# Whole score units copied by ScalarE, two adds moved to VectorE, indirect stores in one run

## The chip, the cores and the metric

The kernel runs on one core of one Trainium2 chip. Its engines are TensorE (PE in the profile; PEld is its weight load), VectorE (DVE), ScalarE (ACT), GpSimd (POOL) and SyncE (SP, which issues transfers). The metric is the device time of one execution, in microseconds (us).

## What is computed

One decoder layer on x of shape (4, 1024, 256), float32: a bidirectional linear attention with 16 heads of width 16, a cross attention to 154 context rows, and a mixture of 8 experts with two experts per token. The change lies in the first of the three. Cut to what matters:

```python
dxprev = 0.5 * (left + right) - x                 # x is layer-normed here
xk = x + dxprev * (time_maa_k + mk)               # likewise xw, xv, xr, xg
r, k, v = xr @ W_r.T, xk @ W_k.T, xv @ W_v.T
g = silu(xg @ W_g.T)
w = -exp(time_decay + tanh(xw @ time_decay_w1) @ time_decay_w2)
cs = cumsum(w); cf, cb = clipped differences of cs to its middle
A_f = einsum('bhik,bhjk->bhij', r * exp(cf), k * exp(-cf))
A_b = einsum('bhik,bhjk->bhij', r * exp(-cb), k * exp(cb))
A = where(lower, A_f, A_b)                        # lower: i >= j
y = einsum('bhij,bhjk->bhik', A, v)               # then group norm, * g, @ W_o.T
```

Every token's two experts are then chosen; `entry` (token number and gate) is stored to a table in memory at the slot that a rank among the tokens gives.

## The kernel before

The four batches run one after the other (`each_batch`), then eight experts. Each engine has its own instruction list, written out by hand; semaphores join them. Nothing is planned by a compiler: an instruction waits for its semaphores, and everything behind it on its engine waits too.

PSUM is cut into three units of 128x1024 float32 (two PSUM banks each) and two single banks. The steps that use a unit take the three in turn, in the order that `unit_order` writes out; TensorE fills a unit when the step three places earlier has been drained (`unit_is_free`), and `unit_drained` is counted up by the instruction that reads it last.

Head of a batch. For each of the five mixed inputs (W, V, K, R, G) TensorE makes the mixing product (`mixing`), VectorE scales it by dx (`scale`), and x is added: for W by VectorE (L1075, one 128x2048 add), for V, K, R, G by GpSimd (`mix`, L1299, two halves of 128x1024). TensorE's products for K, R and G wait for that add (`mixed_stream`, `stream`). VectorE's list in `batch` is: scale K, two scans (L1085), clipping (L1089 to L1093), scale R, multiply k twice per half (L1098, L1099), scale G, multiply q (L1104, L1105), and so on. In batches two to four GpSimd also stores the previous batch's `entry` rows to the table, with 16 indirect transfers (`scatter`, L1292): eight ahead of the K add, eight ahead of the R add. The slots come from VectorE's `slots`, which needs the `rank8` product (L1245); the gates (`gates`, L999 on) stand ahead of it.

Score steps. Each batch has 16 steps: two halves of the channels (c), eight token tiles (t). In step n TensorE fills two units, Af and Ab, named for the two halves of the eight heads; each holds the backward scores (d = 1) and the forward scores (d = 0) of four heads. ScalarE copies the backward half of a unit, 128x512, to SBUF (`a_half`, L881); VectorE overwrites it with the forward half where `lower` says so, by a predicated copy straight from the unit (L1151), and this frees the unit. Two steps later TensorE multiplies the result with the values (`values`, L624). ScalarE's list in the loop also holds, in steps 0 to 3, the widening of q for the second half (`widen`, L844), and later copies of finished output banks (L822), squares (L867) and roots (L873, L892) for the group norm, whose products `var0` and `rs0` take two more places among the units in the second half. VectorE's list holds the reciprocals (L1132, L1155) and the gating (`gated`, three passes).

## Time and profile before

| | |
|---|---|
| time, median of 3 runs | 1292.96 us (1287.75 to 1293.5) |
| the profiled execution's own time | 1291.77 us |
| its span | 1290.0 us |
| TensorE busy (matmul) | 996.8 us, 77% of the span |
| VectorE busy | 661.4 us, 51% |
| ScalarE busy | 455.0 us, 35% |
| GpSimd busy | 424.1 us, 33% |
| TensorE's granted clock, mean | 0.878 of full speed |

The attention batches take the first 836 us of the span, the experts the rest. A share of busy time is a mean over stages with different limits; what a change is worth in a stage is read from the waits in that stage. In a row of waits the engine that stands is named first, then the one that released it. In a timeline a row is one instruction, or a run of like ones (xN); in brackets stands how long the engine had been idle before it, and what ended that.

### The profile page before, as it was taken

The page shows a single profiled execution, that of the slowest core. Times are in us where ns is not written, and L with a number is a line of the kernel's source. Part 1 is how long each engine was busy: PE and PEld are TensorE (multiplying, and loading weights), DVE is VectorE, ACT ScalarE, POOL GpSimd, SP SyncE. Part 2 cuts the span into 40 slices and gives each one's busy share as a digit, 9 for nine tenths or more (in the row PEclk, how much of TensorE's full clock was granted, in tenths as well). Part 3 has the DMA queues.
Part 4 walks back from the last instruction along what each step waited for, and adds up shares of the span by engine and source line. Part 5 has one row for each costly group of instructions (what it writes and reads, how often), then busy time and mean ns, then how long its engine had stood idle before and what let it go on. Part 6 is the DMA issues. An engine that isn't in the chain of part 4 may idle for free. (4 is left out here: it accounts for less than half of the span.)

```text
span 1290.0 us, 21004 instructions
## 1 busy us (share of the span) xinstructions
PE 996.8 (77%) x8723; PEld 757.8 (59%) x8723; DVE 661.4 (51%) x1270; ACT 455.0 (35%) x662; POOL 424.1 (33%) x323
## 2 busy tenths in 40 slices
PE   4877787677778686778687776028999999999985
PEld 3445565344566344466345465016988988889875
DVE  5854578634577744578844564123334434434341
ACT  2345341335341334432324431025345245254340
POOL 2410011720010640011650010567765656655223
PEclk9998888887897797898798897559999999999998
DMA  6000011000011000011000001041524424335112
GB/s 198 1 1 2 21 38 66 1 2 2 21 38 66 1 1 2 2 58 66 1 1 2 2 20 66 7 149 42 130 43 90 108 57 99 61 91 112 17 17 34
DMA packets 48932, 55.94 MB, mean 43 GB/s; under 512 B 7633, under 2 KB 44486, under 8 KB 48710
## 3 DMA queue, kind: packets, MB, share of 16 engines
q1 hardware_dynamic: 32454, 37.67, 9.3%
q0 software_dynamic: 16384, 16.92, 7.9%
q8 instruction: 70, 1.15, 0.4%
q14 instruction: 24, 0.20, 0.1%
HBM read 36.49 MB, written 18.09 MB: 42 GB/s over the span
## 5 line engine op out<-in xcount | busy, mean ns | idle before, releaser
L1446 PE MATMUL unit<-dn_hi,hid_hi 128*128 128x256 f32 x512 | 151.1, 295 | 21.1 <-issue 21.1
L1448 PE MATMUL unit<-dn_hi,hid_lo 128*128 128x256 f32 x512 | 149.3, 292 | 0.0
L1447 PE MATMUL unit<-dn_lo,hid_hi 128*128 128x256 f32 x512 | 148.9, 291 | 0.0
L1430 POOL DMA_INDIRECT out<-added,now_dest x64 | 112.5, 1759 | 98.1 <-DVE added L1563 81.8
L1580 DVE TENSOR_TENSOR hid_lo<-wide,hid_hi 128x1024 fp32r<-128x1024 f32 x64 | 78.3, 1225 | 107.3 <-ACT hid_hi L1514 107.3
L428 PE MATMUL unit<-mixed,mat_t 128*128 128x512 f32 x192 | 97.8, 671 | 34.9 <-POOL mixed L1299 32.5
L1446 PEld LDWEIGHTS unit<-dn_hi,hid_hi 128*128 128x128 f32 x512 | 102.8, 201 | 23.0 <-issue 23.0
L1318 POOL MEMSET kf<- 128x1024 f32 x4 | 4.4, 1092 | 326.0 <-PE bank L624 326.0
L1513 ACT ACTIVATE wide<-unit 128x1024 f32<-128x1024 f32 x64 | 65.8, 1028 | 123.9 <-PE unit L1448 118.6
L1446 PE MATMUL unit<-rows_hi,up_hi 128*128 128x512 f32 x256 | 101.2, 395 | 5.3 <-ACT hid_hi L1514 3.8
L1447 PEld LDWEIGHTS unit<-dn_lo,hid_hi 128*128 128x128 f32 x512 | 102.8, 201 | 0.0
L1448 PEld LDWEIGHTS unit<-dn_hi,hid_lo 128*128 128x128 f32 x512 | 102.3, 200 | 0.0
L1447 PE MATMUL unit<-rows_lo,up_hi 128*128 128x512 f32 x256 | 101.0, 394 | 0.0
L1448 PE MATMUL unit<-rows_hi,up_lo 128*128 128x512 f32 x256 | 100.8, 394 | 0.0
L1299 POOL TENSOR_TENSOR mixed<-mixed,xt 128x1024 f32<-128x1024 f32 x32 | 70.8, 2239 | 87.0 <-DVE mixed L1066 86.9
L428 PEld LDWEIGHTS unit<-mixed,mat_t 128*128 128x128 f32 x192 | 40.7, 217 | 88.6 <-issue 51.7
L1563 DVE TENSOR_SCALAR added<-unit,now_gate 128x256 f32<-128x256 f32 x64 | 28.0, 479 | 122.0 <-PE unit L1448 122.0
L1151 DVE COPY_PREDICATED mixed<-lower,unit 128x512 f32<-128x512 int32 x88 | 58.9, 721 | 60.5 <-ACT mixed L881 60.5
L1292 POOL DMA_INDIRECT table<-entry,slot_u x64 | 73.4, 1147 | 48.0 <-DVE slot_u L1033 30.1
L1283 POOL TENSOR_TENSOR rstd<-var,half_power 128x4 f32<-128x4 f32 x24 | 27.2, 1132 | 188.0 <-DVE var L968 188.0
L1412 POOL DMA_INDIRECT cell<-table,now_at x64 | 65.4, 1022 | 59.8 <-DMA out<-added,now_dest 29.4
L1417 POOL DMA_INDIRECT rows<-tokens,row x64 | 65.9, 1029 | 50.3 <-DVE row L1536 32.9
(237 smaller groups left out, 2048.0 us busy)
## 6 DMA issues: line engine op xcount, KB each, us to landing
up_stage<-w_gate SPq DMA_DIRECT2D x8, 1024.0 KB, 5.7
dn_stage<-w_down SPq DMA_DIRECT2D x8, 1024.0 KB, 9.8
x_in<-x SPq DMA_DIRECT2D x4, 1024.0 KB, 5.5
out<-xb SPq DMA_DIRECT2D x4, 1024.0 KB, 4.4
tokens<-xn SPq DMA_DIRECT2D x4, 1024.0 KB, 4.5
decay<-mask SPq DMA_DIRECT2D x4, 616.0 KB, 4.3
q_wide<-mats SPq DMA_DIRECT2D x8, 256.0 KB, 6.8
out<-v_pad SPq DMA_DIRECT2D x1, 1024.0 KB, 7.2
```

Of the source, the lines that this page charges most:

```text
L428: mm = pe.matmul(o[:, a:z], lhs[c], rhs[c][:, a:z], start=c == 0, stop=c == len(lhs) - 1)
L1151: dve.copy_predicated(a_half(n, h), lower[:].unsqueeze(1).unsqueeze(1).broadcast_to([P, 2, 2, P]), score_half(u, 0)).then_inc(drains(b, f" ...
L1292: pool.indirect_dma_start(table, bass.IndirectOffsetOnAxis(slot_u[:, t, k:k + 1], 0), entry[:, t, k, :], None).then_inc(scattered, 16)
L1299: pool.tensor_tensor(m, m, xt[:, :, 1 + i * 512:1 + (i + 1) * 512], ALU.add).then_inc(mixed_ready, 1)
L1412: pool.indirect_dma_start(cell[:, t, :], None, table, bass.IndirectOffsetOnAxis(now_at[:, t:t + 1], 0)).then_inc(cell_loaded, 16)
L1417: pool.indirect_dma_start(rows[k][:, t, :], None, tokens, bass.IndirectOffsetOnAxis(row[k][:, t:t + 1], 0)).then_inc(rows_loaded[t // 2], 16)
L1430: pool.indirect_dma_start(out, bass.IndirectOffsetOnAxis(now_dest[k][:, t:t + 1], 0), added[k][:, t, :], None, compute_op=ALU.add).then_in ...
L1446: pe.matmul(o, lh, rh, start=i == 0, stop=False)
L1447: pe.matmul(o, lh, rl, start=False, stop=False)
L1448: mm = pe.matmul(o, ll, rh, start=False, stop=i == n - 1)
L1513: act.activation(wide[f % 2][:], unit[f % 2][:], ACT.Gelu).then_inc(gelu_ready, 1)
L1580: dve.tensor_tensor(hid_lo[:, f, :], wide[f % 2][:], hid_hi[:, f, :], ALU.subtract).then_inc(hid_ready, 1)
```

## The change

Five edits go together.

1. ScalarE copies a whole unit (128x1024, both directions) to SBUF and this frees the unit. VectorE's predicated copy then chooses the direction inside SBUF and counts a new semaphore `chosen`, for which the value products wait. Each of the three buffers for a step is now a whole pair: `whole` (where the chosen halves were) and a new tensor `part`.
2. The widening of q for the second half stands ahead of the score steps on ScalarE.
3. The adds of x for K and R are made by VectorE, as one 128x2048 add each, behind a drain: K after the scans, R after its scaling. GpSimd keeps V and G.
4. GpSimd's 16 indirect stores stand in one run, between its V add and its G add.
5. VectorE makes the rank product (`rank8`) ahead of the gates.

```diff
--- before.py
+++ after.py
@@ -203,7 +203,8 @@
         mixed_k = sb("mixed", [P, 2, NC * S])
         mixed = [mixed_k[:, i].rearrange("p (c s) -> p c s", c=NC) for i in range(2)]
         y = mixed[0]
-        a_t = [mixed[1][:, i].rearrange("p (h i) -> p h i", h=HC) for i in range(2)] + [xt2[:, 1].rearrange("p (h i) -> p h i", h=HC)]
+        whole = [mixed[1][:, i] for i in range(2)] + [xt2[:, 1]]
+        part = [sb(f"scores{i}", [P, 1024]) for i in range(3)]
         k_tok = mixed_k[:].rearrange("p a (t d) -> p a t d", d=D)
 
         t5 = sb("t5", [P, 5, S // 4])
@@ -261,9 +262,9 @@
         bank_drained = [sem(f"bank{k}_drained") for k in range(BANKS)]
         x_loaded, ctx_loaded, mask_loaded = sem("x_loaded"), sem("ctx_loaded"), sem("mask_loaded")
         var_ready, rstd_ready, xn_ready = sem("var_ready"), sem("rstd_ready"), sem("xn_ready")
-        xx_ready, w_mixed, mixed_ready = sem("xx_ready"), sem("w_mixed"), sem("mixed_ready")
+        xx_ready, w_mixed, vg_mixed, kr_mixed = sem("xx_ready"), sem("w_mixed"), sem("vg_mixed"), sem("kr_mixed")
         clip_ready, exp_ready, tanh_ready = sem("clip_ready"), sem("exp_ready"), sem("gate_tanh_ready")
-        wide_ready, b_copied = sem("q_wide_ready"), sem("backward_scores_copied")
+        wide_ready, chosen = sem("q_wide_ready"), sem("scores_chosen")
         av_done = sem("av_done")
         state_ready = sem("states_ready")
         sq_ready, rs_ready, yg_ready = sem("squares_ready"), sem("rs_ready"), sem("yg_ready")
@@ -340,13 +341,13 @@
             at = t * D * 2 + pair * 4 * HD
             return v_flat[:, at:at + 6 * HD].rearrange("p (k x) -> p k x", k=2)[:, :, 0:HD]
 
-        def a_half(n, h):
-
-            return a_t[n % 3][:, 4 * h:4 * h + 4, :].rearrange("p (r k) i -> p r k i", r=2)
-
-        def score_half(u, d):
-
-            return u[:].rearrange("p (r d k i) -> p r d k i", r=2, d=2, k=2)[:, :, d]
+        def both_ways(flat):
+
+            return flat.rearrange("p (r d k i) -> p r d k i", r=2, d=2, k=2)
+
+        def scored(n, h):
+
+            return both_ways((whole[n % 3], part[n % 3][:])[h])[:, :, 1]
 
         SCORED = ("Af", "Ab")
 
@@ -509,8 +510,10 @@
             def mixed_stream(b, s):
                 if s == W:
                     pe.wait_ge(w_mixed, b + 1)
+                elif s in (V, G):
+                    pe.wait_ge(vg_mixed, b * 4 + (2 if s == V else 4))
                 else:
-                    pe.wait_ge(mixed_ready, b * 4 * NC + NC * s)
+                    pe.wait_ge(kr_mixed, b * 2 + (1 if s == K else 2))
                 return mixed[(s + 1) % 2]
 
             def stream(b, s):
@@ -617,11 +620,11 @@
                             rows = slice(32 * g, 32 * g + 32)
                             pe.matmul(o[rows, cols], state[rows, 1, c, NT - 2 - t, :], qb[rows, c, t * P:(t + 1) * P],
                                       start=t == 0, stop=False, skip_group_check=True)
-                    for name in SCORED:
-                        unit_is_drained(pe, b, f"{name}{c}{t}")
+                    pe.wait_ge(chosen, 2 * (b * NC * NT + n + 1))
                     for k in range(HC):
                         g = k // 2 * 32
-                        mm = pe.matmul(o[g:g + 32, cols], v_pad[:, t, c * HC + k, :], a_t[n % 3][:, k, :],
+                        mm = pe.matmul(o[g:g + 32, cols], v_pad[:, t, c * HC + k, :],
+                                       scored(n, k // 4)[:, k // 2 % 2, k % 2],
                                        start=False, stop=k % 2 == 1, skip_group_check=True)
                     mm.then_inc(av_done, 1)
 
@@ -872,17 +875,17 @@
                     k = bank_is_full(act, b, step)
                     act.activation(sd[rows, :], k[rows, 0:256], ACT.Sqrt, bias=eps[rows, :]).then_inc(bank_drains(b, step), 1)
 
+                unit_is_drained(act, b, "r1")
+                for i in range(4):
+                    widen(1, i // 2, i % 2)
+
                 for n in range(NC * NT):
                     c, t = n // NT, n % NT
                     if n >= 3:
                         act.wait_ge(av_done, b * NC * NT + n - 2)
                     for h, name in enumerate(SCORED):
                         u = unit_is_full(act, b, f"{name}{c}{t}")
-                        act.copy(a_half(n, h), score_half(u, 1)).then_inc(b_copied, 1)
-                    if n == 0:
-                        unit_is_drained(act, b, "r1")
-                    if n < 4:
-                        widen(1, n // 2, n % 2)
+                        act.copy((whole[n % 3], part[n % 3][:])[h], u[:]).then_inc(drains(b, f"{name}{c}{t}"), 1)
                     if n >= 5 and n % 4 == 1:
                         head_out((n - 2) // NT, (n - 2) % NT // 4)
                     if n == NT + 1:
@@ -1074,17 +1077,22 @@
                 dve.drain()
                 dve.tensor_tensor(mixed[1], mixed[1], xt[:, :, 1:S + 1], ALU.add).then_inc(w_mixed, 1)
 
+            def add_inputs(s):
+
+                dve.drain()
+                m = mixed[(s + 1) % 2]
+                dve.tensor_tensor(m, m, xt[:, :, 1:S + 1], ALU.add).then_inc(kr_mixed, 1)
+
             def batch(b, more):
                 turn = b + 1
 
                 scale(b, K)
-
                 dve.memset(ps[:, :, 0:1], 0.0)
                 for c in range(NC):
                     unit_is_drained(dve, b, f"dw{c}")
                     dve.tensor_tensor_scan(ps[:, c, 1:S + 1], cv["ones"][:, 0:1].broadcast_to([P, S]), ew[:, c, :],
                                            0.0, ALU.mult, ALU.add)
-                dve.drain()
+                add_inputs(K)
                 for c in range(NC):
                     dve.tensor_scalar(cf[:, c, :], ps[:, c, 1:S + 1], ps[:, c, MID + 1:MID + 2], -CLIP, ALU.subtract, ALU.max)
                     dve.tensor_scalar(cb[:, c, :], ps[:, c, 0:S], ps[:, c, MID:MID + 1], -CLIP, ALU.subtract, ALU.max)
@@ -1092,6 +1100,7 @@
                 dve.tensor_scalar(cf[:], cf[:], CLIP, None, ALU.min)
                 dve.tensor_scalar(cb[:], cb[:], CLIP, None, ALU.min).then_inc(clip_ready, 1)
                 scale(b, R)
+                add_inputs(R)
                 for c in range(NC):
                     u = unit_is_full(dve, b, f"k{c}")
                     dve.wait_ge(exp_ready, b * 4 + 2)
@@ -1145,11 +1154,10 @@
 
                     c, t = n // NT, n % NT
                     for h, name in enumerate(SCORED):
-                        u = unit_is_full(dve, b, f"{name}{c}{t}")
-                        dve.wait_ge(b_copied, b * 2 * NC * NT + 2 * n + h + 1)
-                        dve.sem_inc(waited["dve"], 1)
-                        dve.copy_predicated(a_half(n, h), lower[:].unsqueeze(1).unsqueeze(1).broadcast_to([P, 2, 2, P]),
-                                            score_half(u, 0)).then_inc(drains(b, f"{name}{c}{t}"), 1)
+                        unit_is_drained(dve, b, f"{name}{c}{t}")
+                        forward = both_ways((whole[n % 3], part[n % 3][:])[h])[:, :, 0]
+                        dve.copy_predicated(scored(n, h), lower[:].unsqueeze(1).unsqueeze(1).broadcast_to([P, 2, 2, P]),
+                                            forward).then_inc(chosen, 1)
                     if n == NT + 3:
                         unit_is_drained(dve, b, "var0")
                         dve.reciprocal(rs, sd).then_inc(rs_ready, 1)
@@ -1238,12 +1246,12 @@
                 i.then_inc(hot_ready, 1)
                 if more:
                     scale(b + 1, V)
-                gates(turn)
                 u = unit_is_full(dve, b, "pre")
                 if not more:
                     dve.tensor_copy(tot[:].rearrange("p k e -> p (k e)"), u[:, 512:512 + 2 * NE])
                 dve.tensor_tensor(rank8[:].rearrange("p t k e -> p (t k e)"), u[:, 0:NT * 2 * NE],
                                   hot[:].rearrange("p t k e -> p (t k e)"), ALU.mult).then_inc(drains(b, "pre"), 1)
+                gates(turn)
                 slots()
                 if not more:
                     experts_slots()
@@ -1296,19 +1304,14 @@
                 for i in range(2):
                     unit_is_drained(pool, b, f"mix{s}{i}")
                     m = mixed[(s + 1) % 2][:, :, i * 512:(i + 1) * 512]
-                    pool.tensor_tensor(m, m, xt[:, :, 1 + i * 512:1 + (i + 1) * 512], ALU.add).then_inc(mixed_ready, 1)
+                    pool.tensor_tensor(m, m, xt[:, :, 1 + i * 512:1 + (i + 1) * 512], ALU.add).then_inc(vg_mixed, 1)
 
             def batch(b, more):
-                half = NT if b else 0
                 mix(b, V)
                 if b:
                     routed(b)
-                for i in range(half):
-                    scatter(i)
-                mix(b, K)
-                for i in range(half, 2 * half):
-                    scatter(i)
-                mix(b, R)
+                    for i in range(2 * NT):
+                        scatter(i)
                 mix(b, G)
                 if b:
                     pool.wait_ge(scattered, b * 16 * 2 * NT)
```

## Rows read from the trace of the kernel before

**Rows 1.** Waits, whole span: who waited for whom, us, times, longest.

```profile
PE unit L594 <- DVE mixed L1151: 35.9, 32, 2.4
...
PE unit L428 <- POOL mixed L1299: 32.5, 6, 7.7
```

**Rows 2.** TensorE timeline, heads of batches one and two: start, us, what [idle].

```profile
68.30 15.38 PE L428 MATMUL unit<-mixed,mat_t 128*128 128x512 f32 x32 [1.11 <-DVE kb L1099]
...
263.37 16.83 PE L428 MATMUL unit<-mixed,mat_t 128*128 128x512 f32 x32 [4.64 <-POOL mixed L1299]
```

**Rows 3.** Timeline of TensorE, score steps of the second batch.

```profile
293.71 1.24 PE L594 MATMUL unit<-q_wide,kb 32*128 32x256 f32 x8 [2.40 <-DVE mixed L1151]
...
304.90 0.71 PE L594 MATMUL unit<-q_wide,kb 32*128 32x256 f32 x8 [0.49 <-DVE mixed L1151]
...
307.71 0.71 PE L594 MATMUL unit<-q_wide,kb 32*128 32x256 f32 x8 [0.51 <-DVE mixed L1151]
...
318.93 0.71 PE L594 MATMUL unit<-decay,kb 32*128 32x256 f32 x8 [0.51 <-DVE xt L1151]
...
325.17 0.71 PE L594 MATMUL unit<-decay,kb 32*128 32x256 f32 x8 [0.90 <-DVE mixed L1151]
...
329.31 0.71 PE L594 MATMUL unit<-decay,kb 32*128 32x256 f32 x8 [1.83 <-ACT dx L892]
...
335.04 0.71 PE L594 MATMUL unit<-decay,kb 32*128 32x256 f32 x8
```

**Rows 4.** ScalarE timeline, second batch, ahead of and in the score steps.

```profile
281.16 1.92 ACT L860 COPY mixed<-unit 128x1024 f32<-128x1024 f32 x2
...
291.32 1.07 ACT L881 COPY mixed<-unit 128x512 f32<-128x512 f32 x2 [5.63 <-PE unit L594]
...
306.12 1.07 ACT L881 COPY mixed<-unit 128x512 f32<-128x512 f32 x2 [0.70 <-PE unit L594]
...
321.81 1.06 ACT L867 ACTIVATE xt<-mixed 128x1024 f32<-128x1024 f32 x1
...
327.49 1.28 ACT L892 ACT_TABLE_LOAD   x1
```

**Rows 5.** Timeline of VectorE, score steps of the second batch.

```profile
306.84 1.34 DVE L1151 COPY_PREDICATED mixed<-lower,unit 128x512 f32<-128x512 int32 x2 [1.47 <-ACT mixed L881]
...
346.77 1.73 DVE L1132 RECIPROCAL dx<-dx 64x256 f32<-64x256 f32 x1
```

**Rows 6.** Groups by line and form: busy us, mean ns | idle before.

```profile
L860 ACT COPY mixed<-unit 128x1024 f32<-128x1024 f32 x16 | 15.4, 1018 | 2.7 <-PE unit L564 2.7
...
L844 ACT ACTIVATE decay<-qf,cst 128x1024 f32<-128x1024 f32 x8 | 9.3, 1161 | 0.0
...
L1075 DVE TENSOR_TENSOR mixed<-mixed,xt 128x2048 f32<-128x2048 f32 x4 | 9.2, 2292 | 0.4
```

**Rows 7.** Timeline of VectorE, heads of the first two batches.

```profile
47.55 6.88 DVE L1085 TENSOR_TENSOR_SCAN decay<-cst,decay 128x1024 f32<-128x1024 f32 x2 [0.32 <-ACT decay L827]
...
63.53 1.23 DVE L1098 TENSOR_TENSOR kf<-unit,kf 128x1024 f32<-128x1024 f32 x1 [1.21 <-ACT kb L840]
...
66.94 1.21 DVE L1099 TENSOR_TENSOR kb<-unit,kb 128x1024 f32<-128x1024 f32 x1
...
233.00 4.47 DVE L1085 TENSOR_TENSOR_SCAN decay<-cst,decay 128x1024 f32<-128x1024 f32 x2 [0.60 <-ACT decay L827]
```

**Rows 8.** GpSimd lines 1292, 1299: ns min/median/max, first and last start; idle before.

```profile
L1292 POOL DMA_INDIRECT table<-entry,slot_u x64: 954/958/2699, 230.7 to 829.0; - x64
...
  issue: 17.9, 60
...
L1299 POOL TENSOR_TENSOR mixed<-mixed,xt x32: 2159/2175/4161, 41.1 to 661.7; 128x1024 f32<-128x1024 f32 x32
```

**Rows 9.** Timeline of VectorE, end of the last batch.

```profile
804.88 0.21 DVE L999 TENSOR_REDUCE esum<-et 128x8 f32<-128x64 f32 x1
...
806.83 0.28 DVE L1245 TENSOR_TENSOR rank<-unit,hot 128x128 f32<-128x128 f32 x1
```


## Prediction

> **What bounds the kernel now.** I read the page's busy shares first: no engine is near full in the four attention batches (the first 836 us; the expert stage after them is not touched), so a batch is a chain of hand-overs, and the list of waits says which are late. Two of its lines are what the change touches [rows 1]: TensorE stands 35.9 us for VectorE's predicated copies, which free a score unit, and 32.5 us, six times, for GpSimd's adds, which finish a mixed input. These 68 us are the ceiling of the gain; the timelines say what is late next once each goes.
>
> *Head of a batch.* In the second batch the product for R starts at 263.37 and had stood 4.64 us for GpSimd [rows 2]; the K product before it stood too. GpSimd is late because eight indirect stores go ahead of its K add and eight more ahead of its R add. The first batch has no stores: there the R product waited for VectorE's kb (1.11 us, 68.30 [rows 2]), so VectorE's own chain is late next.
>
> *Score steps.* One steady step is 304.90 to 307.71: 2.81 us, of which TensorE works 2.30 and stands 0.51 for the predicated copy [rows 3]. Its chain: 1.22 us after the scores begin ScalarE's half copy starts (306.12 [rows 4]), 0.72 later VectorE's (306.84, two in 1.34, the first about 0.72 [rows 5]), and 0.15 after that one ends TensorE goes on.
>
> **The head, part by part.** After the change the chain runs on VectorE from the end of the scans to the R product:
> - K add: 128x2048 with both inputs in SBUF takes 2.29 on VectorE [rows 6]; with its drain 2.37. The R add is the same again.
> - Clipping and scaling R: in the first batch the scans end at 54.43, and the first k multiply starts at 63.53 after 1.21 idle [rows 7], so 7.89 of work. The idle, for ScalarE's exponentials, vanishes under the R add.
> - Four multiplies: 63.53 to 68.15, 4.62 [rows 7]; release 0.15 (68.30).
> - Sum: 2.37 + 7.89 + 2.37 + 4.62 + 0.15 = 17.4 us.
>
> Second batch: the scans end at 237.47 [rows 7] and R started at 263.37, 25.9 later, so 8.5 us are gained. The same two rows of the third and fourth batch lie 24.8 and 26.1 apart: 7.4 and 8.7. First batch: no GpSimd add runs beside the scans any more, so 6.88 becomes the second batch's 4.47 [rows 7]; 47.55 + 4.47 + 17.4 = 69.4 against 68.30: 1.1 lost. The rank product, placed ahead of the gates, frees a unit sooner, but the second decay product still waits for scaling K, and the scan had stood only 0.60 for its input [rows 7]: between 0 and 0.9 a batch, I take 0.4, in three batches 1.2. Head: 24.6 + 1.2 - 1.1 = **24.7 us** gained. The K product, released by the K add, ends before the multiplies need it: its second half waits for the first half of scaling R, which the 17.4 contains.
>
> *The sixteen stores in one run.* GpSimd's G add is queued behind them, and the G product behind that. The first store is at 230.7; one takes 0.958 at the median and 2.70 at the longest, with 0.30 between (17.9 over 60) [rows 8]. The cover is the R product: 16 of its 32 matmuls at 0.43, 6.9 us. So G is wanted at about 254.9 + 6.9 = 261.8, its add (two halves of 2.18 [rows 8]) must start by 257.4, and the stores may take 26.7. All at the median they take 20.2; with five stretched to the longest, beside scans and adds, 28.9. I take 26 and count 0. Beyond that cover each us costs one in each of three batches.
>
> That the adds on VectorE might be held: the later scans, also with two inputs in SBUF, take 2.24 each beside the stores (4.47 for two [rows 7]), while it is the stores that are stretched, so I count 0, and price the other outcome as the second rival. The Trainium skill (SBUF — State Buffer, Who interferes with whom) says that a VectorE instruction with two SBUF inputs contends with a GpSimd instruction that reads SBUF, and that whichever began first keeps the shared ports to its end. By that rule, with which the first batch's 6.88 us of scans beside GpSimd's add agree, an add could be the one that waits: the sum would be the second rival's.
>
> **The score steps.** ScalarE's whole copy is 128x1024 from PSUM: 1.02 for one [rows 6], 1.92 for two in a row [rows 4], so a pair with the next release 1.97; the pair of half copies takes 1.07. A unit is free after ScalarE alone. The step becomes 1.22 + 1.02 + 0.15 = 2.39, just above TensorE's 2.30: 0.42 gained. The predicated copies, now all in SBUF, lie between 0.57 (512 elements at the pace of the adds) and 1.12 (at that of the scans); I take today's 0.72. Their results are wanted two steps later, so up to 1.2 each ScalarE's 2.39 hides them.
> - Step 0 to 1: VectorE's copy waited for the running sums; now ScalarE's first copy frees the unit, 291.32 + 1.02 + 0.15 = 292.5 against 293.71 [rows 3, 4]: 1.2 in three batches, 0.4 in the first, which had no such wait.
> - Widening q for the second half moves ahead of the loop: four of 1.16 [rows 6], 4.6 us, into ScalarE's 5.63 idle before the first copy [rows 4]. Cost 0; without that cover up to 4.6 a batch.
> - Steps 1 to 4: 0.4 twice; from 2 to 3 TensorE had no gap. 0.8.
> - Steps 4 to 9: 5 x 0.42, less 0.24 where a bank copy (0.6) behind pair 5 delays the next: 1.8.
> - Step 9 to 11 was 6.24 (318.93, 325.17 [rows 3]). Step 11 wants both units of step 10, and between those pairs ScalarE has a bank copy and a square, 1.65 (its pair ended 2.29 after 318.93, the square at 322.87 [rows 4]). After: 1.22 + 1.97 + 1.65 + 0.15 + 1.97 + 0.15 = 7.1: 0.9 lost.
> - Step 11 to 12 was 4.14: ScalarE's table load and root (327.49 [rows 4]) behind its pair. The pair is 0.9 longer: 0.9 lost.
> - Step 12 to 13 (329.31 to 335.04 [rows 3]) is TensorE's and stays.
> - Step 13 to the end of the half reciprocal was 13.46 (335.04 to 348.50 [rows 3, 5]): three gating passes stood ahead of the predicated copy that freed step 14. Now, from step 13: pair 13 to 3.2, bank copy and half square (estimated at 1.3 from the 1.65) to 4.5, pair 14 to 6.55, step 15 at 5.8, pair 15 to 9.0, root to 9.5, last predicated copy 9.8, reciprocal (1.73) to 11.5. Gained 1.95.
>
> Per batch 1.2 + 0.8 + 1.8 - 0.9 - 0.9 + 1.95 = 3.95, in the first 3.15: **15.0 us**.
>
> **The end.** In the last batch the gates come after the rank product. They ran from 804.88 to the rank at 806.83 [rows 9] beside TensorE's counting, for which the rank must now wait. Between 0 and 1.9 us lost; I take 0.9, the middle.
>
> **Sum.** The profiled execution took 1291.77 (span 1290.0 and 1.8 around it), 1.2 under the median of the three, 1292.96. 1291.77 - 24.7 - 15.0 + 0.9 = **1253 us**.
>
> **Rivals.**
> 1. *ScalarE takes VectorE's place in the score steps.* If a whole copy beside the next scores takes 1.44 and not 1.02, a step is again 2.81. For it: ScalarE gets 16 x 0.9 = 14.4 us more work a batch, and already loses twice 0.9 above. Against: the same form took 1.02 beside transposes. The 15.0 us are gone: 1268.
> 2. *The adds are held by the stores.* Each of six adds waits for a store or stretches as the first batch's scans did (6.88 for 4.47), some 2 us each, 12 in all: 1265. Against: the scans beside stores did not stretch.
> 3. *Slower than before: the run of stores makes the G product late.* Place: GpSimd between 230.7 and its G add. If every store takes 2.70 + 0.30, sixteen take 48 and not 26.7, and G is 21.3 late in three batches: 1253 + 64 = 1317. It decides from 2.5 us a store (13 us late each). For it: stores do stretch beside VectorE's work, and more of that work now stands there. Against: the median is 0.958.
> 4. *The change doesn't do what it says*: the value products stand for the choice as the scores did. That needs predicated copies over 1.2 us; at 1.46 each a step is 2.9 and the loop gives nothing, 1268 as in 1.
>
> **How the numbers follow.** Forecast 0.68 (1243 to 1262 by itself: 4 us on the head, 6 on the steps); rivals 1 and 4 together 0.15, rival 2 0.10, rival 3 0.04; 0.03 for less than 1243. The range takes in rivals 1 and 2 and some of both together: 1239 to 1272. A measurement of this kernel can tell about 0.5%, 6 us, from no change. Faster by more than that 0.90 (all but rival 3 and mixtures of the others worse than priced), within it 0.05, slower 0.05.
>
> **What would show it.** Right: R products 17 to 18 us after the scans' end in every batch; scans of 4.5 in the first; TensorE's waits for GpSimd's adds nearly gone; steady steps of 2.4 with the waits put down to ScalarE. Wrong: predicated or whole copies over 1.2 us, adds over 2.6, a G product that stands for GpSimd by several us, or steps 9 to 12 longer by more than the 1.8 counted.

## The result, and the profile after

The changed kernel took 1249.24 us (median of 4 runs, 1244.44 to 1250.96), the kernel before, run beside it, 1290.61 (1287.75 to 1293.5): a ratio of 0.9673, 95% interval 0.9634 to 0.9713. It is faster by 3.3%. The forecast was 1253, its range 1239 to 1272. The profiled execution took 1248.31; its span is 1246.5, which is 43.5 us under the span before.

Groups by line and form after the change (engine, operation, out<-in, form, count | busy us, mean ns of one | idle before it and its releaser); they answer to [rows 6] and [rows 8]:

```profile
L1300 POOL DMA_INDIRECT table<-entry,slot_u x64 | 80.6, 1260 | 48.8 <-DVE slot_u L1036 30.5 <-issue 18.3
L888 ACT COPY scores<-unit 128x1024 f32<-128x1024 f32 x64 | 65.2, 1019 | 0.0
L1159 DVE COPY_PREDICATED scores<-lower,scores 128x512 f32<-128x512 int32 x64 | 47.0, 734 | 9.9 <-ACT scores L888 9.9
L1307 POOL TENSOR_TENSOR mixed<-mixed,xt 128x1024 f32<-128x1024 f32 x16 | 34.5, 2178 | 99.5 <-DVE mixed L1069 99.4
L1084 DVE TENSOR_TENSOR mixed<-mixed,xt 128x2048 f32<-128x2048 f32 x8 | 18.3, 2292 | 0.7
L1093 DVE TENSOR_TENSOR_SCAN decay<-cst,decay 128x1024 f32<-128x1024 f32 x8 | 18.0, 2281 | 1.1 <-ACT decay L830 1.1
```

The whole copy takes 1.02 us as forecast, the choice in SBUF 0.734 (0.72 was taken), the eight adds 2.29 each beside the stores. The stores are what stretches: 1.26 on average, 1.33 to 1.38 in the three batches where VectorE works beside them, 0.96 in the run behind the last batch.

TensorE's waits over the span, largest that the change touches (us, times, longest), against [rows 1]:

```profile
PE unit L597 <- ACT mixed L888: 11.0, 13, 1.2
PE unit L597 <- ACT dx L895: 10.7, 4, 2.7
PE unit L505 <- DVE kb L1108: 9.4, 4, 2.4
...
PE unit L581 <- issue: 7.3, 5, 2.6
```

The 35.9 us for VectorE's choices and the 32.5 us for GpSimd's adds have gone. What is late next is ScalarE's whole copy in the score steps and VectorE's own chain in the head, as the forecast had it.

The head of the second batch on VectorE and GpSimd (start, us, line, what, [idle <- releaser]): the first store, the second scan and a store beside it, and the G add behind the last store, against [rows 7, 8]:

```profile
224.82 1.24 POOL L1300 DMA_INDIRECT table<-entry,slot_u  x1 [3.83 <-DVE slot_u L1036]
...
229.57 2.29 DVE L1093 TENSOR_TENSOR_SCAN decay<-cst,decay 128x1024 f32<-128x1024 f32 x1 [0.81 <-ACT decay L830]
229.83 2.79 POOL L1300 DMA_INDIRECT table<-entry,slot_u  x1 [0.30 <-issue]
...
251.50 4.31 POOL L1307 TENSOR_TENSOR mixed<-mixed,xt 128x1024 f32<-128x1024 f32 x2
```

TensorE's timeline in the same batch, against [rows 2, 3]:

```profile
249.02 16.10 PE L429 MATMUL unit<-mixed,mat_t 128*128 128x512 f32 x32 [0.17 <-DVE kb L1108]
...
269.45 1.95 PE L581 MATMUL unit<-v_pad,mixed 128*32 128x32 f32 x190
273.97 1.21 PE L581 MATMUL unit<-v_pad,mixed 128*32 128x32 f32 x66 [2.57 <-issue]
...
298.47 0.71 PE L597 MATMUL unit<-decay,kb 32*128 32x256 f32 x8
...
300.85 0.71 PE L597 MATMUL unit<-decay,kb 32*128 32x256 f32 x8 [0.29 <-ACT mixed L888]
...
305.22 0.71 PE L597 MATMUL unit<-decay,kb 32*128 32x256 f32 x8 [1.18 <-ACT scores L888]
...
310.21 0.71 PE L597 MATMUL unit<-decay,kb 32*128 32x256 f32 x8 [2.68 <-ACT dx L895]
```

The product for R starts at 249.02, 17.16 us after the scans' end at 231.86 (17.16, 17.15 and 17.70 in the other batches). A steady step is 298.47 to 300.85, 2.38; the two behind it, 4.37 and 4.99, grew by 0.95 and 0.85. The row of L581 with 2.57 of "issue" (TensorE waits for nothing that the profile shows) comes back below: it is the product of the state, 256 short matmuls, and it stood 2.01 there before the change too.

Stage by stage, from the starts of the first and the sixteenth score step and of the instruction that ends the slots (`slot_u`), in us over the four batches:

| stretch | before | after | change |
|---|---|---|---|
| slots to first score step, three batches | 176.5 | 151.5 | -25.0 |
| scans to first score step, first batch | 46.30 | 46.65 | +0.35 |
| score steps to the end of the half reciprocal | | | -23.2 |
| from there to the slots | | | +7.5 |
| ahead of the first scan; behind the last slots | | | -1.7; -1.4 |

All rows together are the 43.5 us of the span. The score steps gained 8 more than forecast, the stretch behind them lost 6.6 more. The experiments ask where both come from, and what of the head is the adds and what the order of the stores.

### The profile page after: what moved, and what is told of

The parts are those of the page before. It is cut to its first block and busy times, and to the rows that moved or that the text cites. A ratio compares the mean times of both kernels' runs of the same rounds, so it can differ in the third digit from the quotient of the medians.

```text
span 1246.5 us, 20808 instructions
## 1 busy us (share of the span) xinstructions
PE 995.2 (80%) x8723; PEld 759.2 (61%) x8723; DVE 683.5 (55%) x1278; ACT 507.7 (41%) x662; POOL 396.4 (32%) x307
## 3 DMA queue, kind: packets, MB, share of 16 engines
q8 instruction: 69, 1.13, 0.4%
## 5 line engine op out<-in xcount | busy, mean ns | idle before, releaser
L429 PE MATMUL unit<-mixed,mat_t 128*128 128x512 f32 x192 | 92.6, 639 | 6.4 <-DVE kb L1108 2.9
L1300 POOL DMA_INDIRECT table<-entry,slot_u x64 | 80.6, 1260 | 48.8 <-DVE slot_u L1036 30.5
L1307 POOL TENSOR_TENSOR mixed<-mixed,xt 128x1024 f32<-128x1024 f32 x16 | 34.5, 2178 | 99.5 <-DVE mixed L1069 99.4
L1517 ACT ACTIVATE hid_hi<-unit 128x1024 fp32r<-128x1024 f32 x64 | 65.3, 1020 | 0.0
```

Of the source, the lines that this page charges most:

```text
L429: mm = pe.matmul(o[:, a:z], lhs[c], rhs[c][:, a:z], start=c == 0, stop=c == len(lhs) - 1)
L1300: pool.indirect_dma_start(table, bass.IndirectOffsetOnAxis(slot_u[:, t, k:k + 1], 0), entry[:, t, k, :], None).then_inc(scattered, 16)
L1307: pool.tensor_tensor(m, m, xt[:, :, 1 + i * 512:1 + (i + 1) * 512], ALU.add).then_inc(vg_mixed, 1)
L1517: act.activation(hid_hi[:, f, :], unit[f % 2][:], ACT.Gelu).then_inc(h_drained[f % 2], 1)
```

## Experiments

Times are medians; a ratio is to the kernel before, run beside it, with its 95% interval. "Heads" are the three stretches from the slots to the first score step, "tails" the four from the sixteenth step to the slots; they sum to 176.5 and 326.3 before, 151.5 and 335.2 after.

**One part alone: the scores.** The kernel before with edits 1 and 2; their core:

```diff
-    act.copy(a_half(n, h), score_half(u, 1)).then_inc(b_copied, 1)
+    act.copy((whole[n % 3], part[n % 3][:])[h], u[:]).then_inc(drains(b, f"{name}{c}{t}"), 1)
...
```

> The kernel before with the score part of the change alone (whole copies by ScalarE, the choice in SBUF, the widening ahead of the loop); GpSimd's adds, its stores and the gates stay as they were. My theory: the two parts add up. The sixteen starts of score steps of a batch span 47 us where they spanned 53, about 24 us over four batches, the first four steps included; heads keep their 57 to 60 us; the stretches behind the score steps grow by 0 to 9 us in all, by TensorE's clock. That gives 1266 to 1276 us. Rival: the gain of the first four steps (11 us of the 23 in the changed kernel) needs the earlier R product; then they keep their old 3.7 us, and the time is 1277 to 1284 us.

1273.07 (0.9871, 0.9815 to 0.9927). The sixteen starts span 185.4 over four batches where they spanned 212.3 (after: 187.6), and the first four steps are as short as after. The rival falls: the gain of the first steps does not need the earlier head. Tails sum to 335.0.

**One part alone: the head.** The kernel before with edits 3, 4 and 5; of these the stores:

```diff
-    for i in range(half):
-        scatter(i)
-    mix(b, K)
-    for i in range(half, 2 * half):
-        scatter(i)
-    mix(b, R)
+        for i in range(2 * NT):
+            scatter(i)
...
```

> The kernel before with the other part alone (the adds of K and R on VectorE, the sixteen stores in one run, the gates behind the rank product); scores as before. My theory: the three heads with stores fall from 57 to 60 us to 50 to 52, 25 us in all, the score steps keep 53 us a batch, and the stretches behind them keep their 73 to 86 us: about 1265 us. Rival: the 9 us that the changed kernel lost behind the score steps come with this part (gates later, stores in one run), not with the score steps; then those stretches grow by 9 us here too, and the time is about 1274 us.

1270.47 (0.9847, 0.9787 to 0.9907). Heads sum to 151.7, 24.8 less than before; tails to 325.3. So the two parts add up in the stretches that they touch, and the 9 us of the tails do not come with the gates or the stores.

**The adds back on GpSimd, the stores behind its last add.** VectorE's `add_inputs` is gone, and on GpSimd:

```diff
+    for s in (V, K, R, G):
+        mix(b, s)
     if b:
         routed(b)
         for i in range(2 * NT):
             scatter(i)
-    mix(b, G)
```

> The changed kernel with the adds of K and R back on GpSimd, and the sixteen stores behind its G add: the stores are in nobody's way, and VectorE has no adds. Theory A: the gain of the head is the order of the stores; what the adds cost VectorE (4.6 us a batch) comes back nearly whole, as the first batch shows, where no stores run and the head is 0.4 us longer with the adds on VectorE than before. Then heads are 0.4 to 1 us shorter than in the changed kernel, and the time is 1245 to 1249 us. Theory B: the adds on VectorE bring a gain by themselves, since GpSimd's halves come 2.2 us after the scaled half each; then heads are 2 to 4 us longer than in the changed kernel, and the time is 1255 to 1263 us.

1289.1 (1.0021, 0.9987 to 1.0056): the gain of the head and of the scores together is lost, which neither theory had. The product for R is earlier, as theory A said: 21.15 us after the scans' start (228.39 to 249.54), 22.55 after the change. But the heads are 69.65, 62.91 and 57.54. TensorE's timeline of this kernel in the second batch, the product of the state:

```profile
267.84 0.50 PE L581 MATMUL unit<-v_pad,mixed 128*32 128x32 f32 x34
271.75 0.20 PE L581 MATMUL unit<-v_pad,mixed 128*32 128x32 f32 x1 [3.41 <-issue]
274.90 0.21 PE L581 MATMUL unit<-v_pad,mixed 128*32 128x32 f32 x1 [2.95 <-issue]
...
294.15 1.21 PE L581 MATMUL unit<-v_pad,mixed 128*32 128x32 f32 x66 [0.64 <-issue]
295.29 1.24 PE L597 MATMUL unit<-q_wide,kb 32*128 32x256 f32 x8
```

It takes 27.5 us instead of 5.7, and nothing is named for it but "issue". The stores were issued from 255.29 to 275.5. In the third and fourth batch the same product takes 20.8 and 15.4. The transfer queues of this kernel in three stretches of 8 us (packets, MB, share of 16 engines), 263 to 271, 271 to 279 and 287 to 295; in the one between, 279 to 287, neither queue has a row:

```profile
q0 software_dynamic: 192, 0.01, 2.0%
...
q0 software_dynamic: 160, 0.01, 1.6%
...
q8 instruction: 1, 0.02, 0.9%
```

From 263 to 287 the queue that brings instructions has no packet; its next one comes in the last stretch, and there, from 290.29 on, TensorE runs the last 161 of the 256 matmuls in three pieces. In the changed kernel one came between 268 and 274 and one between 274 and 280, over the same product. So the loading of instructions may be the way by which the stores hold TensorE up, but it is only argued: 53 matmuls ran in ten pieces from 271 to 287 without a packet of that queue, in the third and fourth batch it brought one beside the stores, and why nothing moves from 279 to 287, when the stores' packets are through, no row says. The Trainium skill (Runtime: NRT & Kernel Launch, Instruction fetch mechanics) says that an engine's instructions are refilled in blocks of 16 KiB by a transfer queue of its own, and that this is mostly hidden. The trace agrees on the block (69 packets, 1.13 MB in the changed kernel). If the idle time put down to issue is this refill, it is not hidden here, with 2.57 us in a batch whose stores were long through and over 20 beside stores, and the measurement decides.

**Stores in GpSimd's gaps.** On the kernel of the last experiment; nine stores are issued before the G add, seven behind it:

```diff
-    for s in (V, K, R, G):
-        mix(b, s)
...
+    for i in range(6):
+        scatter(i)
+    mix(b, R)
+    for i in range(6, 9):
+        scatter(i)
+    mix(b, G)
+    for i in range(9, 2 * NT):
+        scatter(i)
```

> The adds of K and R back on GpSimd, and the sixteen stores in its idle stretches: six behind the K add, three behind the R add, seven behind the G add, issued about 10 us earlier than where all stand behind the G add. There the product of the state (256 short matmuls, 5.7 us in the changed kernel) took 26 us, its gaps put down to issue, while the stores ran. Theory A: stores that run beside that product hold up the loading of TensorE's instructions; seven stores that end before it leave it at 6 us. The R product then starts 21 us behind the start of the scans where it takes 22.5 us in the changed kernel, the heads are 1 to 2 us shorter, and the time is 1242 to 1247 us. Theory B: the gaps come from something else in that kernel (GpSimd's adds in the head); then they stay, heads are 58 to 70 us, and the time is 1275 to 1300 us.

1269.39 (0.9868, 0.9826 to 0.991). The issue of the last seven ended at 272.1 in the second batch, 4.1 us ahead of the product of the state (276.24), and that product still took 14.8, with single gaps of 2.78 and 4.10. In the third batch, also 4.1 ahead, it took 12.7; in the fourth, 2.8 ahead, 6.7. Heads 58.72, 56.55 and 49.21. Theory A's number is wrong: that the issue is over some us ahead of the product is not enough, and the distance alone does not set the loss. The time misses theory B's range too; whether the stores or GpSimd's adds make the gaps, the next kernel tells, which has the same adds.

**Stores beside the score steps.** The kernel with the stores behind the last add, with all sixteen held:

```diff
     routed(b)
+    pool.wait_ge(chosen, 2 * (b * NC * NT + 1))
...
     for i in range(2 * NT):
         scatter(i)
```

> The adds of K and R back on GpSimd, and the sixteen stores held until the first score unit of the batch is chosen, so that they run beside the score steps. Theory A: stores hold up TensorE wherever its instructions have to be loaded; the score steps, some 50 matmuls in 2.4 us, then show gaps put down to issue, and the loops of three batches grow by 5 to 20 us each: 1265 to 1300 us. Theory B: only the product of the state with its 256 matmuls in 3.2 us needs instructions that fast; then the steps stay at 2.38 us and the heads shorten by 1 to 2 us: 1243 to 1248 us.

1295.61 (1.0056, 1.0019 to 1.0093). TensorE's waits put down to issue in this kernel:

```profile
PE unit L597 <- issue: 16.0, 10, 6.1
PE bank L616 <- issue: 9.3, 6, 2.3
PE unit L581 <- issue: 8.1, 5, 2.6
PE bank L626 <- issue: 7.8, 5, 4.7
```

The product of the state (L581) is back at its old level, 8.1 in all (8.3 before the change), with the adds on GpSimd: it was the stores. The score and value products stand instead: single steps of 17.9 and 13.6 us in the second batch, and loops of 71.6, 67.9 and 56.0 in the three batches with stores, 47.4 in the first. Theory A's effect holds, with two of the loops longer by more than its 20 us. Its way, the loading of instructions, is not shown: here and in the kernel with the stores in the gaps the instruction queue's next packet begins 0.1 and 0.4 us after TensorE has gone on (320.39 against 320.25, 286.76 against 286.38), so that the queue's silence may follow from TensorE's standing. The heads, free of stores, are 46.77, 48.52 and 49.25, 7 us shorter in all than in the changed kernel.

**Seven of the stores late in the batch.** Nine stores stand in the gaps behind the K and R adds, and:

```diff
     powers(b * 6 + 4)
+    if b:
+        for i in range(9, 2 * NT):
+            scatter(i)
+        pool.wait_ge(scattered, b * 16 * 2 * NT)
...
     powers(b * 6 + 4 + 2 * more)
```

> The adds of K and R on GpSimd, six stores behind the K add, three behind the R add, and the other seven late in the same batch, behind the powers of the second normalisation, where GpSimd idles 16 us and TensorE runs 32 long matmuls in 7.4 us. Theory A: stores cost TensorE time only where many short matmuls need instructions; the head then has none of that, heads fall by 1 to 2.3 us a batch against the changed kernel (47 to 50 us), the stretch behind the score steps keeps its 84 to 89 us, and the time is 1240 to 1247 us. Theory B: the seven stores hold up the eighty short matmuls that follow there (4.5 us in the changed kernel) or make the last powers late; then that stretch grows by 4 to 15 us in three batches, and the time is 1255 to 1290 us.

1256.34 (0.9712, 0.9678 to 0.9745). Heads sum to 148.5, 3 less than after, and the time put down to issue in the product of the state is 8.7, near the usual. But two tails are 94.7 and 90.6. GpSimd's timeline in the second batch says why:

```profile
374.58 1.07 POOL L1293 DMA_INDIRECT table<-entry,slot_u  x1 [0.30 <-issue]
388.50 2.17 POOL L1284 TENSOR_TENSOR rstd<-var,half_power 128x4 f32<-128x4 f32 x2 [12.86 <-DMA table<-entry,slot_u]
```

I had put the wait for the stores' landing ahead of the last powers, and GpSimd waited 12.9 us for it; the powers, due at about 381 by the changed kernel's, are late. In the last batch, where it waited 13.9, the tail is 74.4, against 73.9 in the changed kernel. Theory B had named late powers as one of its causes and is right in the time. The wait behind the powers was not tried.

Of the head, then: with GpSimd making the adds and no store in its way (the stores beside the score steps) a head is about 2.3 us shorter than in the changed kernel. So where no store stands in the way the adds on VectorE bring no gain; what they bring here is that GpSimd is free to issue the stores early, ahead of its G add and far from the product of the state.

**Extra matmuls in two idle stretches.** The changed kernel's output product behind the score steps (L674) takes 3.72 us in the first and last batch and 6.16 in the second, 6.14 in the third:

```profile
149.07 3.72 PE L674 MATMUL unit<-mat_t,mixed 128*128 128x256 f32 x16 [1.25 <-DVE mixed L1135]
...
330.27 6.16 PE L674 MATMUL unit<-mat_t,mixed 128*128 128x256 f32 x16 [0.81 <-DVE mixed L1135]
```

```diff
+    for i in range(7 if step == "rs1a" else 0):
+        pe.matmul(o[:, 0:256], ident, cst[:, 0:256], start=True, stop=True)
...
...
+    for i in range(2):
+        pe.matmul(o[:, 0:256], ident, cst[:, 0:256], start=True, stop=True)
     pe.wait_ge(yg_ready, b * 3 + 2)
```

> The changed kernel with matmuls that nobody reads in two idle stretches of TensorE: seven of 128x128x256 ahead of the spread of the first half of the last normalisation (it idles 2.2 us there), two ahead of the output product (0.8 us idle). Theory A: the output product's 6.16 us at a clock of 0.55 to 0.60 in the second batch, where the first batch's took 3.72 us at 1.00, follow from that idle time; with it filled the clock stays up, and the second and third batches' stretches behind the score steps lose 2.4 to 5 us each: 1239 to 1246 us. Theory B: the clock falls by what TensorE did over a longer time, or falls elsewhere instead; then the time stays within 3 us of the changed kernel's, or is up to 3 us longer where the extra matmuls stand in the way.

1248.03 (0.9681, 0.9626 to 0.9736). Busy time by engine with TensorE's granted clock (third number from the right) in the stretch of that product, second batch, first of the changed kernel, then with the extra matmuls:

```profile
330.29:336.79 6.50, 6.50 (x20) 4.82 (x20) 0.00 (x0) 0.50 (x1) 0.33 (x1) 0.62 0.39 97
```

```profile
333.29:339.79 6.50, 5.75 (x29) 3.94 (x28) 1.55 (x3) 1.72 (x5) 0.97 (x1) 1.00 0.36 100
```

With the stretches filled the product takes 3.72 in all four batches, and the tails sum to 329.3, 5.9 less. So it is the clock, and what TensorE did before it. The median, 1.2 us lower, did not follow: in this execution the first scan starts 1.7 us later, the first head is 1.9 and the expert stage 2.2 us longer, none of which the edit touches. Theory A's mechanism held, its time did not, and theory B's "within 3 us" did; that the tails' gain is real in the median is not shown.

**The choice made twice.**

```diff
+    for twice in range(2):
+        dve.drain()
+        i = dve.copy_predicated(scored(n, h), lower[:].unsqueeze(1).unsqueeze(1).broadcast_to([P, 2, 2, P]),
+                                forward)
+    i.then_inc(chosen, 1)
```

> The changed kernel with every choice in SBUF made twice by VectorE, one behind the other. My theory: a score step of 2.38 us is TensorE's own work, ScalarE's two whole copies (2.04 us) and VectorE's two choices (1.47 us) stand beside it. Doubled, VectorE needs four choices of 0.735 us, 2.94 us, and the gaps between them: the steps 4 to 9 rise to 3.0 to 3.3 us, those that were 4.37 and 4.99 by VectorE's and ScalarE's other work rise by as much, and the time is 1270 to 1290 us. Rival: the steps are set by the way of one unit through the three buffers (matmul, copy, choice, matmul) and not by a sum on one engine; then the second choice adds its 0.735 us once a unit at most and the steps rise by 0.3 us or not at all: 1249 to 1256 us.

1299.37 in one run, above the range that I had given. Timeline of VectorE in its second batch:

```profile
309.31 1.55 DVE L1161 COPY_PREDICATED xt<-lower,xt 128x512 f32<-128x512 int32 x2
310.95 1.54 DVE L1161 COPY_PREDICATED scores<-lower,scores 128x512 f32<-128x512 int32 x2
312.58 1.56 DVE L1161 COPY_PREDICATED mixed<-lower,mixed 128x512 f32<-128x512 int32 x2
```

From 301 to past 330 VectorE does not stand; two units take 3.27 us, and so does the steady step, 3.27 to 3.28 (in the other batches the steps grow only from the seventh to the ninth on). VectorE's sum sets the steady step, and the rival falls. The step of 4.37 did not rise as I had expected, it fell to 3.85 to 4.09, and the one of 4.99 stayed. In the change VectorE's 1.47 a step had room to about 2.4, as the forecast's fourth rival put it. Tails grew by 20 us to 355.9; I had not counted that, and its cause is open.

**The widening in the loop.**

```diff
-    unit_is_drained(act, b, "r1")
-    for i in range(4):
-        widen(1, i // 2, i % 2)
...
+    if n < 4:
+        widen(1, n // 2, n % 2)
```

> The changed kernel with the widening of the queries for the other half back between the copies of the first four steps. My theory: ahead of the loop it lies in 5.6 us in which ScalarE waits for nothing else; in the loop its four instructions of 1.1 us stand in the way of the copies. The first four steps rise by 0.5 to 1.1 us each, 2 to 4 us a batch, and the time is 1257 to 1265 us. Rival: these steps are not set by ScalarE (in the changed kernel they vary from 2.3 to 3.6 us by TensorE's clock); then nothing moves, 1247 to 1252 us.

> The changed kernel with the widening back in the loop, the same kernel as in the earlier single look (1245 us), now timed. Theory A: its first four steps at the full clock take 2.86 us where the changed kernel's take 2.33, so the edit is worth 2 us a batch at most, and what the look showed is the spread of the clock: 1247 to 1256 us. Theory B: with the widening in the loop the score steps begin earlier by as much as they lose, or the clock comes up earlier: no difference or a gain, 1242 to 1247 us.

A first single execution took 1245.03, under both ranges of the first text; the median of four more is 1255.12 (1245.3 to 1260.82; 0.9729, 0.9695 to 0.9763). At the full clock the first steps take 2.86 us, 0.5 more than the changed kernel's 2.33: about 2 us a batch where the clock is up, as theory A of the second text has it. In sum no gain shows: the sixteen starts span 185.1 and 188.2 in the two profiles, 187.6 in the changed kernel. The intervals of the two kernels overlap, so the time does not settle it either. These two profiles are one kernel, and their tails sum to 332.4 and 326.4: in the first batch the output product took 6.11 us in one and 3.72 in the other:

```profile
153.52 6.11 PE L674 MATMUL unit<-mat_t,mixed 128*128 128x256 f32 x16 [0.81 <-DVE mixed L1135]
```

```profile
155.83 3.72 PE L674 MATMUL unit<-mat_t,mixed 128*128 128x256 f32 x16 [1.24 <-DVE mixed L1135]
```

**The extra matmuls and the widening in the loop together** (both diffs above).

> The kernel with the extra matmuls in the two idle stretches of TensorE, and the widening in the loop as well. Theory A: the two add: the output product stays at 3.72 us in all four batches and the time is that of the widening alone less 0 to 6 us. Theory B: clock that is kept up behind the score steps is lost again further on, as with the extra matmuls alone (1248 us); no difference to the widening alone within 2 us.

1251.45 (0.9704, 0.9666 to 0.9743), 3.7 under the widening alone, which is inside the spread of either. The output product takes 3.72 in all four batches again, and the tails sum to 327.0. The time does not tell the theories apart.

**The gates ahead of the rank product.**

```diff
+    gates(turn)
     u = unit_is_full(dve, b, "pre")
...
-    gates(turn)
     slots()
```

> The changed kernel with the gates back ahead of the rank product at the end of each batch. My theory: the gates' work of VectorE then stands between the rank product's PSUM and the slots in the three batches where nothing covers it, the stretches behind the score steps grow by about 1 us each, and the time is 1249 to 1254 us. Rival: the gates run while VectorE waits for TensorE's rank product anyway; nothing moves, 1244 to 1250 us.

1259.5 in one run. Where the edit acts it costs what was expected, about 1 us a batch. At the second batch's end VectorE takes 6.08 us from its next instruction behind scaling V to the slots (410.65 to 416.73), 5.87 in the changed kernel (404.45 to 410.32): 0.2. From the slots to the first scan it is 3.33 instead of 2.76, and 3.56 and 3.55 instead of 2.76 in the other two: 0.6 to 0.8 more, since the unit that the rank product holds comes free later. Only in the last batch do the slots come 0.95 sooner. That makes 2 us; the rest of the 10 lies in tails (+3.7), loops (+1.7), the first head (+2.0) and the expert stage (+3.4), for the most part where the edit changes nothing. As a test of the whole time it is inconclusive.

No kernel of these beats the changed one by more than the runs can tell.

## Why the prediction was right, and where it was not

- **Head, 24.7: right, by its own steps.** The scans of the first batch take 4.47, the product for R starts 17.15 to 17.16 after the scans' end in the first three batches and 17.70 in the fourth (17.4 forecast), and the heads gave 25.0 - 0.35. The rank product ahead of the gates let the scans start 0.68, 0.80 and 0.47 sooner after the slots (0.4 taken); in the second batch the second scan lost as much again, 0.81, standing for its input.
- **The run of stores, 0: right.** The sixteen took 224.82 to 251.50, 26.7 (26 taken), and G was not late. Rivals 2 and 3 fall: the adds kept 2.29 beside the stores, and a store took 1.67 with its gap (26.7 over sixteen), under the 2.5 from which rival 3 would have decided. The step's condition was too small, though. It looked for who waits for GpSimd; the experiments with the stores later show that TensorE's short matmuls stand for the stores themselves. That this cost nothing here was not foreseen: the run was over 17 to 19 us before the product of the state in each of the three batches.
- **Score steps, 15.0: mis-sized, 23.2.** The mechanism held: steady steps of 2.38 (2.39 forecast), ended by ScalarE. By pieces over four batches, forecast and measured: steps 0 to 1 -4.0 and -4.9; 1 to 4 -3.2 and -6.3; 4 to 9 -7.2 and -8.7; 9 to 11 +3.6 and +2.0; 11 to 12 +3.6 and +3.4; 12 to 13 0 and +1.4; 13 to the half reciprocal -7.8 and -10.2. Two steps were mis-sized for a reason that can be named. *Steps 1 to 4* were priced from one batch in which they ran at 3.71, with "no gap" from 2 to 3. The granted clock there was 0.50 to 0.53; after the change it came up sooner in some of the steps, and a step is 3.27 to 3.6 at the low level (1.2 GHz) and 2.33 at the full one (2.4 GHz):

```profile
289.37:293.37 4.00, 1.94 (x24) 1.11 (x16) 3.42 (x8) 2.05 (x3) 0.00 (x0) 0.53 0.02 4
293.37:297.37 4.00, 2.09 (x16) 1.30 (x16) 1.62 (x4) 1.62 (x4) 0.00 (x0) 0.50 0.00 0
```

```profile
275.11:279.11 4.00, 2.81 (x35) 1.97 (x32) 3.41 (x8) 1.88 (x2) 0.00 (x0) 0.74 0.02 4
279.11:283.11 4.00, 2.82 (x32) 1.53 (x27) 2.30 (x4) 2.26 (x4) 0.00 (x0) 0.69 0.02 4
```

  The first fence is the kernel before, the second the changed one, from the first score step of the second batch on; TensorE was busy 4.0 of those 8 us before the change and 5.6 after it. Why the clock comes up sooner is only argued from that. *The pairs of copies* in 9 to 11 and at the end were counted at 1.97 each; where another copy follows, a pair takes 1.81 (299.69 to 301.50 on ScalarE), and the bank copy in 4 to 9 cost nothing. At the end the clock helped too: the last step took 3.65 to 4.22 at 0.59 to 0.70 before and 2.97 at 1.00 after. The +1.4 in 12 to 13 is one step, 7.08 at 0.55 in the last batch.
- **The end, 0.9: right in its place, and 6.6 short for the stretch.** In the last batch the slots come 6.75 us after the counting began, 5.86 before: 0.9 lost. But the stretch lost 7.5 in all, and the other 6.6 no step had. In two batches 4.9 of it is the output product at a clock of 0.60 and 0.62; these two tails, 89.0 and 88.7, ran at a mean clock of 0.81, the other two at 0.88 and 0.85. It isn't the moved work: the scores alone lost 8.7 in the tails, the same scores in the kernel with the stores last nothing (326.1), and one kernel's two profiles differ by 6.0. The profiles together say more. With the old scores (two profiles) the clock fell in the last score step, to 0.59 to 0.70 in all eight batches, and all eight output products took 3.72. With the new scores the last step has 1.00 in every batch, and in the ten profiles without extra matmuls 16 of 40 output products took 5.45 to 6.27. So the new score steps seem to move the fall of the clock into the tail. How much of the 7.5 that costs on average stays open.
- **The sum** of the profiled execution came out 5 under the forecast because two misses of opposite sign, -8.2 and +6.6, nearly cancel, and stretches that the change does not touch gave 3.1 (first scan, experts). That it came so near is luck in these two terms; the head, the run of stores and the steady step are not. The experts' stage alone lies between 479.6 and 483.3 in the profiles here.
- **Rivals 1 and 4** fall: whole copies take 1.02 beside the next scores, and the choice 0.734 stays under the 1.2 that ScalarE hides; made twice, it sets the steady step.

## What to carry to other kernels

When a step is held by two engines handing over one PSUM buffer, let one engine empty it whole and do the second operation in SBUF: each step then pays one hand-over, and the sum of the second engine is free until it passes the first's. Before moving a run of indirect stores, look for the stretches with hundreds of short matmuls and keep the run well ahead of them: 17 to 19 us ahead cost nothing here, 4 us ahead cost 7 and 9 us in two batches. Price a step at both levels of the clock, since one batch of one execution shows only one of them.

## What had not been expected of the hardware

- Indirect stores hold up TensorE where it runs many short matmuls: the product of the state took 27.5 us instead of 5.7 with sixteen stores issued from 12.5 us ahead of its start to 7.6 behind it, and score steps up to 17.9 instead of 2.38. By which way is open: a silent instruction queue goes with it in the second batch of all three kernels, but in two of them TensorE goes on before the queue does.
- GpSimd waited 10.8 to 13.9 us behind the last issue for the landing of the stores late in a batch (three batches).
- A scan of VectorE beside GpSimd's adds takes 3.54 us on average (eight scans of the kernel with the stores last) and 2.28 without them; beside stores it keeps 2.28 and the store is stretched, to 2.79 at 229.83 in the changed kernel (0.96 undisturbed). The Trainium skill (SBUF — State Buffer, Who interferes with whom) says that a VectorE instruction with two SBUF inputs contends with a GpSimd instruction that reads SBUF; the scans beside adds agree.
- A predicated copy of 128x512 takes as long from SBUF (0.734) as it did from PSUM (0.72).
